# Second layer's context attention: one set of score products per key tile, and plainly multiplied keys

## What was changed

- The `score` products are gone. `score_t` moves from five steps later to the head of its own step. ScalarE copies its four banks to `weights_t` (eight slots in place of three), and the shift is added there, in SBUF, five steps later.
- The maximum is kept elementwise: VectorE folds each tile's scores into `highest` (two operations of 256 columns a head; one in a unit's first tile), folds that once a unit to 128 columns (`fold`), TensorE transposes it (`turned`), and one reduction over 4 x 128 gives the row maxima. `minima_out` and `minima_in` still go through DRAM.
- ScalarE copies the spread maxima into a PSUM bank (`spread`), from which VectorE reads them.
- All keys are plain products of four 512-column matmuls, with their bias added by ScalarE. The `pair` products, GpSimd's block sums and VectorE's joins are gone.
- The ring has two banks in place of three, and the `sums` products go to the second half of `attended`.

```diff
-    KEYS, VALUES, SLOTS = 13, 12, 3
+    KEYS, VALUES, SLOTS = 5, 12, 8
...
-        bank = [s.ps(f"bank{n}", [P, CH]) for n in range(3)]
+        bank = [s.ps(f"bank{n}", [P, CH]) for n in range(2)]
+        spread = s.ps("spread", [P, HG, P])
...
     def pe_step(n):
-            out = [("score", u, c)] * (u < NU) + [("key", u + 1, c)] * (u + 1 < NG) + pair_tiles(n)
-            values = value_tiles(n)
-            out += [("sums", u - 2)] * (c == 2 and u >= 2 and u - 2 not in TALLIED) + values[:len(values) - 1]
-            out += [("score_t", *divmod(n - NCH - 1, NCH))] * (0 <= n - NCH - 1 < NU * NCH) + values[-1:]
+            out = [("score_t", u, c)] * (u < NU) + [("sums", u - 2)] * (c == 2 and u >= 2 and u - 2 not in TALLIED)
+            out += [("key", u + 1, c)] * (u + 1 < NU) + value_tiles(n) + [("turned", u)] * (c == NCH - 1 and u < NU)
...
     def act_step(n):
-            out = [("key", u + 1, c)] * (u + 1 < NG) + [("first", t[1], t[2]) for t in pair_tiles(n) if t[0] == "pair_a"]
+            out = [("copy", u, c, r) for r in range(HG)] * (u < NU) + minima[:1] + [("spread", u - 1)] * (c == 1 and 1 <= u <= NU)
             values = value_tiles(n)
-            return minima[:1] + out + values[:len(values) - 1] + exps[:2] + values[-1:] + exps[2:] + minima[1:]
+            out += [("key", u + 1, c)] * (u + 1 < NU) + values[:len(values) - 1]
+            return out + exps[:2] + minima[1:] + values[-1:] + exps[2:]
...
     def dve_step(n):
-            out = [("max", u, c, r) for r in range(HG)] * (u < NU) + pair_tiles(n) + [("heads", u - 2)] * (c == 2 and u >= 2)
+            out = [("max", u, c)] * (u < NU) + [("fold", u)] * (c == NCH - 1 and u < NU) + [("heads", u - 2)] * (c == 2 and u >= 2)
...
+                    if what == "copy":
+                        n, r = u * NCH + t[2], t[3]
+                        act.wait_ge(scored_t, n * HG + r + 1)
...
+                        nc.scalar.copy(weights_t[:, n % SLOTS, r], score[r][:].rearrange("p (k q) -> p k q", q=P)).then_inc(copied, 1)
+                    elif what == "spread":
+                        act.wait_ge(shift_landed, 16 * (u + 1))
...
+                        nc.scalar.copy(spread[:], shift[:]).then_inc(shift_spread, 1)
...
                     elif what == "max":
-                        nc.vector.tensor_reduce(neg_max[:, e, r, c:c + 1], score[r][:], AX.X, ALU.max, negate=True).then_inc(maxed, 1)
...
+                        for r in range(HG):
+                            dve.wait_ge(copied, n * HG + r + 1)
+                            if c == 0:
+                                scores_t = weights_t[:, n % SLOTS, r].rearrange("p k q -> p (k q)")
+                                nc.vector.tensor_tensor(highest[:, r], scores_t[:, 0:HALF], score[r][:, HALF:], ALU.max).then_inc(maxed, 1)
+                            else:
+                                last = nc.vector.tensor_tensor(highest[:, r], highest[:, r], score[r][:, 0:HALF], ALU.max)
+                        if c:
+                            link(last)
+                            for r in range(HG):
+                                nc.vector.tensor_tensor(highest[:, r], highest[:, r], score[r][:, HALF:], ALU.max).then_inc(maxed, 1)
+                    elif what == "fold":
+                        dve.wait_ge(maxed, (u + 1) * NCH * HG)
+                        nc.vector.tensor_tensor(folded_max[:], highest[:, :, 0:P], highest[:, :, P:], ALU.max).then_inc(folded, 1)
                     elif what == "minima":
-                        nc.vector.tensor_reduce(row_min[:], neg_max[:, e], AX.X, ALU.min).then_inc(minima_set, 1)
+                        dve.wait_ge(full_d, ring.count(t))
+                        nc.vector.tensor_reduce(row_min[:], ring.bank(t)[:].rearrange("p (r k) -> p r k", k=P), AX.X, ALU.max, negate=True).then_inc(minima_set, 1)
...
                     elif what == "shift":
-                        dve.wait_ge(scored_t, n * HG + r + 1)
+                        dve.wait_ge(copied, n * HG + r + 1)
                         if c == 0 and r == 0:
-                            dve.wait_ge(shift_landed, 16 * (u + 1))
+                            dve.wait_ge(shift_spread, u + 1)
-                        nc.vector.tensor_tensor(weights_t[:, n % SLOTS, r], score[r][:].rearrange("p (k q) -> p k q", q=P),
-                                                shift[:, e, r, :].unsqueeze(1).broadcast_to([P, DC, P]), ALU.add).then_inc(shifted, 1)
+                        nc.vector.tensor_tensor(scores_t, scores_t, spread[:, r, :].unsqueeze(1).broadcast_to([P, DC, P]), ALU.add).then_inc(shifted, 1)
...
                     if what == "score_t":
+                        evicted(("key", u, c))
...
-                                if k == 0 and n + NCH + 1 < NU * NCH:
-                                    pe.wait_ge(maxed, (n + NCH + 1) * HG + r + 1)
+                                if k == 0 and n:
+                                    pe.wait_ge(maxed, (n - 1) * HG + r + 1)
...
+                    elif what == "turned":
+                        pe.wait_ge(folded, u + 1)
+                        for r in range(HG):
+                            last = nc.tensor.transpose(bank_t[:, r * P:(r + 1) * P], folded_max[:, r, :], ident[:])
```

More of the change, by code:

```diff
@@ L1380, in softmax_context @@
     SCALE = 1.0 / math.sqrt(HD)
-    KEYS, VALUES, SLOTS = 13, 12, 3
+    KEYS, VALUES, SLOTS = 5, 12, 8
     HALF = CH // 2
-    S1, S2, S3, S4 = range(4)
-    T1, T2, T3, T4 = range(4)
     with ExitStack() as ctx:
@@ L1395, in softmax_context @@
         ones = s.sb("ones", [P, P])
[L1396 to L1399, removed]
+        picked = weights_t[:, SLOTS - 2:].rearrange("p s r k q -> p (s r k q)").rearrange("p (b k d) -> p b k d", k=2, d=D)
+        highest, folded_max = s.sb("highest", [P, HG, HALF]), s.sb("folded_max", [P, HG, P])
         minima_dram = nc.dram_tensor("context_minima", (NU, HG, P), F32, kind="Internal").ap()
-        shift = s.sb("shift", [P, 2, HG, P])
+        shift = s.sb("shift", [P, HG, P])
         partial = s.sb("partial", [P, 2, HG, P])
@@ L1451, in value_tiles @@
             return [("value", u, c, h) for h in range(2)] * (j < 20) + [("value", u, c, 2)] * (20 <= j < 24)
[L1453 to L1480, removed]
         def last_value(u, c):
@@ L1522, in softmax_context @@
         dve_steps += [t for n in range(STEPS) for t in dve_step(n)] + [("output", B - 1)]
-        ring = SharedRing(bank, [t for t in pe_steps if t[0] not in ("score", "score_t", "attend")],
+        ring = SharedRing(bank, [t for t in pe_steps if t[0] not in ("score_t", "sums", "attend")],
                           {"a": full_a, "d": full_d}, {"a": out_a, "d": out_d},
@@ L1550, in load_context @@
                 def load_context(b, c):
-                    last = last_value(b * NG - 1, c) if (b * NG - 1, c) not in load_no else keys_made(b * NG - 1, c)
+                    last = last_value(b * NG - 1, c) if (b * NG - 1, c) not in load_no else ("key", b * NG - 1, c)
                     sp.wait_ge(ring.full_of(last), ring.count(last))
@@ L1561, in _ @@
                         load_one(k)
[L1562 to L1565, removed]
+                    b, c = divmod(n + 2 * NCH, NG * NCH)
+                    if 1 <= b < B and c < NCH:
+                        load_context(b, c)
                 for c, name in enumerate("qkvo"):
@@ L1583, in _ @@
                         routes.gather(pool, k, b, picked[:, b % 4, k], gathered[b % 2])
[L1584 to L1607, removed]
                 for n in range((NU - len(TALLIED)) * NCH):
                     u, c = divmod(n, NCH)
-                    if n >= 2 and n % 2 == 0 and (n - 2) // 2 < pair_no(NU // 2, 0):
-                        sum_context((n - 2) // 2)
                     pool.wait_ge(exped, (n + 1) * HG)
@@ L1628, in _ @@
                     what, u = t[0], t[1]
-                    if what == "exp":
+                    if what == "copy":
+                        n, r = u * NCH + t[2], t[3]
+                        act.wait_ge(scored_t, n * HG + r + 1)
+                        if r == 0 and n == SLOTS - 2:
+                            act.wait_ge(joined, B)
+                        if r == 0 and n >= SLOTS:
+                            act.wait_ge(attended_chunk, n - SLOTS + 1)
+                            act.wait_ge(summed, min(n - SLOTS + 1, TALLIED[0] * NCH))
+                        nc.scalar.copy(weights_t[:, n % SLOTS, r], score[r][:].rearrange("p (k q) -> p k q", q=P)).then_inc(copied, 1)
+                    elif what == "spread":
+                        act.wait_ge(shift_landed, 16 * (u + 1))
+                        if u:
+                            act.wait_ge(shifted, u * NCH * HG)
+                        nc.scalar.copy(spread[:], shift[:]).then_inc(shift_spread, 1)
+                    elif what == "exp":
                         n, r = u * NCH + t[2], t[3]
@@ L1632, in _ @@
```

(93 more changed lines are left out.)

40 lines of the change are left out of this document (6 added, 34 removed).

## What the kernel has to compute

```python
def _L1_xattn_ref(query, key, value, Wq, bq, Wk, bk, Wv, bv, Wo, bo):
    ...
    q = query @ Wq.T + bq
    k = key @ Wk.T + bk
    v = value @ Wv.T + bv
    q = q.reshape(B, T, NUM_HEADS, HEAD_DIM).transpose(0, 2, 1, 3)
    ...
    scores = jnp.einsum('bhtd,bhsd->bhts', q, k) * scale
    attn = jax.nn.softmax(scores, axis=-1)
    ctx = jnp.einsum('bhts,bhsd->bhtd', attn, v)
    ...
x = x + _L1_xattn_ref(_layernorm(x, axis=-1), ctx_1024, ctx_1024, L1_xattn_Wq, ...)
```

## The kernel as it stood

| what | value |
|---|---|
| time, median of 3 (lowest to highest) | 3946.37 us (3939.22 to 3950.7) |
| the profiled execution: time, span | 3932.24 us, 3930.3 us |
| granted TensorE clock, mean of the span | 0.989 of full speed |
| busy over the span: PE, DVE, ACT, POOL | 3826.5, 2304.9, 1210.3, 1296.6 us |
| busy from 2950 to 3100 us (150 us of this stage): PE, DVE, ACT, POOL | 150.00, 117.77, 46.30, 120.51 us |

### Profiler output for the unedited kernel

How to read it: one execution, slowest core, us unless ns; L and a number is a source line. 1 busy time by engine, 2 the same in 40 slices (tenths; PEclk the granted TensorE clock), 3 DMA queues, 4 the chain that set the end, 5 groups by cost and what they waited for, 6 DMA issues and landing times. The chain is left out here.

```text
span 3930.3 us, 76548 instructions
## 1 busy us (share of the span) xinstructions
PE 3826.5 (97%) x31486; PEld 2846.4 (72%) x31486; DVE 2304.9 (59%) x4840; ACT 1210.3 (31%) x3125; POOL 1296.6 (33%) x1085
## 2 busy tenths in 40 slices
PE   8999999999999999999999999999999999999997
PEld 5777777777777777867756556677777777777785
DVE  4555555555555555545554414577777777776557
ACT  3223223222222322224433221222332332333444
POOL 2020202011010202002222022477787777783222
PEclk9999999999999999999999999999999999999999
DMA  4111122212111212110131473112112112101100
GB/s 151 65 56 64 65 65 65 65 54 76 44 65 48 82 44 76 55 71 23 40 117 48 149 265 124 57 35 57 55 43 57 56 41 58 51 20 31 37 2 22
DMA packets 159845, 254.98 MB, mean 65 GB/s; under 512 B 28112, under 2 KB 66640, under 8 KB 157712
## 3 DMA queue, kind: packets, MB, share of 16 engines
q1 hardware_dynamic: 121872, 188.15, 14.6%
q0 software_dynamic: 13104, 47.98, 3.5%
q10 hardware_dynamic: 24528, 13.96, 1.9%
HBM read 216.97 MB, written 33.10 MB: 64 GB/s over the span
## 5 line engine op out<-in xcount | busy, mean ns | idle before, releaser
L581 PE MATMUL swishmax_attended<-swishmax_weights_t,swishmax_context 128*128 128x128 f32 x4096 | 520.1, 275 | 3.4 <-DVE swishmax_values_t L505 3.4
L581 PEld LDWEIGHTS swishmax_attended<-swishmax_weights_t,swishmax_context 128*128 128x128 f32 x4096 | 487.9, 192 | 3.8 <-issue 3.8
L1632 ACT ACTIVATE context_weights_t<-context_weights_t 128x512 f32<-128x512 f32 x512 | 304.5, 628 | 590.9 <-DVE context_weights_t L1702 587.8
L595 PE MATMUL swishmax_bank<-ahead_stream,ahead_w 128*128 128x512 f32 x1024 | 463.9, 596 | 6.7 <-DMA ahead_stream<-in_context_t_dram 6.7
L1621 POOL TENSOR_TENSOR context_partial<-context_partial,context_weights_t 128x512 f32<-128x512 f32 x300 | 382.2, 1274 | 174.4 <-ACT context_weights_t L1632 154.4
L435 ACT ACTIVATE swishmax_xes<-swishmax_score,swishmax_neg_max 128x512 f32<-128x512 f32 x256 | 177.1, 694 | 807.0 <-DVE swishmax_neg_max L470 807.0
L409 POOL TENSOR_TENSOR swishmax_values_t<-swishmax_pair 128x256 f32<-128x256 f32 x32 | 23.3, 728 | 1170.3 <-ACT swishmax_pair L452 1170.1
L1687 DVE TENSOR_REDUCE context_neg_max<-context_score 128x1 f32<-128x512 f32 x512 | 317.7, 682 | 132.3 <-PE context_score L1788 132.1
L581 PE MATMUL swishmax_attended<-swishmax_weights_t,swishmax_sides 128*128 128x128 f32 x3072 | 384.9, 275 | 0.0
L581 PEld LDWEIGHTS swishmax_attended<-swishmax_weights_t,swishmax_sides 128*128 128x128 f32 x3072 | 363.6, 192 | 0.0
L1702 DVE TENSOR_TENSOR context_weights_t<-context_score,context_shift 128x512 f32<-128x512 f32 x512 | 317.3, 681 | 61.2 <-PE context_score L1803 34.4
(11 more groups left out here) (399 smaller groups left out, 6438.1 us busy)
## 6 DMA issues: line engine op xcount, KB each, us to landing
ahead_stream<-in_context_t_dram SPq DMA_DIRECT2D x78, 1024.0 KB, 5.7
swishmax_context<-in_context_dram POOLq DMA_DIRECT2D x32, 1024.0 KB, 5.9
swishmax_down<-_L_xattn_value_down_dram SPq DMA_DIRECT2D x64, 256.0 KB, 4.9
swishmax_up<-in_L_xattn_value_up_dram SPq DMA_DIRECT2D x32, 512.0 KB, 6.0
ahead_values<-ahead_staged SPq DMA_DIRECT2D x14, 1024.0 KB, 9.6
context_values<-ahead_values SPq DMA_DIRECT2D x56, 256.0 KB
experts_w<-in_L_ffn_W_dram SPq DMA_DIRECT2D x16, 512.0 KB
context_shift<-context_minima ACTq DMA_DIRECT2D x32, 256.0 KB, 4.5
```

Of the source, the lines that this page charges most:

```text
L581: last = nc.tensor.matmul(product(i)[:, m, :], side(left, c, k, m), weights_t[:, n % 2, right, k, :], start=c == 0 and k == 0 and m == 0 a ...
L595: last = nc.tensor.matmul(bank_t[:], w_key[:, k, g * P:(g + 1) * P], context_t[:, c, k, :], start=k == 0, stop=k == DC - 1)
L1632: nc.scalar.activation(weights_t[:, n % SLOTS, r], weights_t[:, n % SLOTS, r], ACT.Exp).then_inc(exped, 1)
```

## Measured

The edit hardly moved the run time (-0.22%).

The changed kernel takes 3927.9 us (median of 16, 3918.38 to 3940.63) against 3940.45 us (median of 16, 3930.07 to 3950.7): a ratio of 0.9978, 95% interval 0.9968 to 0.9988, some 9 us faster. The profiled execution has a span of 3938.7 us, at the upper end of its runs, where the one before had 3930.3 us, at the lower end of its own. So the two traces are compared by the steps of the stage and not by their spans.

The account below looks back on a forecast made before the run. TensorE was taken as the bound, with 100 us counted as saved; a ScalarE and VectorE loop of about equal length leaves steps of about 8.8 us against 9.2, 53 us less in all: 3893 us, range 3845 to 3940.

Parts of the forecast that it names:

- a change within 0.3%: Whole kernel: the outcome class of a time within 0.3% of the kernel before, chance 0.11.
- TensorE's own balance: TensorE in this stage: score products removed, plain keys and transposes added; alone saves about 125 us, counted as 100 for overlap.
- plain keys: Key tiles on TensorE: 3.77 us a tile against 3.55 for the seven products, 25 us more over 112 steps.
- transposes: Running maxima transposed on TensorE: up to 1 us a unit, some 25 us.
- a loop of score copies, maxima, shifts, exponentials and next copies: Through ScalarE and VectorE: averages 8.3 to 8.5 us a step, against 8.4 us left on TensorE.
- its 0.4 us a step: Steps of the stage: from 9.2 to about 8.8 us, 0.4 us less over 128 steps, 53 us in all.
- the way to the other side: Spread maxima reach ScalarE late, holding up copies and key evictions in every unit: 3972 us; slower by over 0.3%, chance 0.10.
- the late fold: In the slower case, on TensorE: the transposes wait for a late fold of the maxima; no size of its own.
- steps of 9.4 us: Step length in the slower case, giving 3972 us for the kernel.

## Afterwards

### Why the prediction was wrong

The main cause of the measured outcome: the change takes some 75 to 95 us from TensorE's path, and gives most of it back because ScalarE, which now has to copy every score tile and evict every key tile, stands still in each of the 32 units until a 2 KB scattered write of the row maxima to DRAM has landed. From the issue of the write to the next issue behind the wait passed 8.4 to 11.8 us, 10.45 at the median, where a new step takes 7.5. With this wait taken away, and the maxima spread as much earlier (each unit shifted by the previous unit's maxima), the changed kernel took 3819.97 us, a ratio to the kernel before of 0.9728, where with the wait it is 0.9978. The same edit in the kernel before gave 0.9938. So the wait costs 2.5% (98 us) after the change and 0.6% (24 us) before it; the difference, some 74 us, is what the change made of it, and without the wait on either side the change is worth 1 - 0.9728 / 0.9938 = 2.1%, about 83 us, where it measured 9. The forecast was 53 us. The measured 3927.9 us lies in the range given (3845 to 3940), but the ratio of 0.9978 is a change within 0.3%, to which the prediction gave 0.11.

Point by point:

- TensorE's own balance was forecast as 100 us less, from 177 us of score products removed and 25 us each for plain keys and transposes added. This held. A unit's first step, in which nothing waits, fell from 8.82 to 7.53 us, and without the wait 96 steady steps fell by 70.7 us, 0.74 us each or 94 us over 128. (Against the kernel before, likewise without its wait, it is 57.1 us, or 76 over 128.) Plain keys took 3.81 us a tile, forecast 3.77, and the transposes 0.6 us a unit, forecast at most 1.
- The step that failed is the next one: what is given back. The sum had one term for it, a loop of score copies, maxima, shifts, exponentials and next copies, sized at 8.3 to 8.5 us and said to give back 47 us, and it put ScalarE's wait for the landing of the maxima at nothing. The loop's operations have the durations forecast (copies 599 ns, half maxima 421 ns, shifts 679 ns), but with the wait gone TensorE is busy for 8.31 us of a mean step of 819.4 / 96 = 8.54 us, so the loop and all other waits together give back at most 0.2 us a step. The wait that was left out costs 0.9 us a step ((904.9 - 819.4) / 96). The forecast reached its 0.4 us a step through a mechanism that hardly binds. (A fall of 0.4 us over 128 steps is also 51 us and not 53.)
- What does bind was named only as the way to the other side, with one chance in ten: maxima that reach ScalarE late and hold up copies and key evictions. That part is right, but the late fold that it put beside it is not there: in the 96 steps TensorE waited 3.4 us for folds, and ScalarE stood still 120.9 us, in 23 waits, for the write alone. The sentence gave steps of 9.4 us, and the steady steps are 904.9 / 96 = 9.43 us; no term was behind that number, so the agreement is luck. Nowhere does the prediction size the trip. The trace of the kernel before had its upper bound, 12.4 us from issue to issue in this timeline:

```profile
2805.66 0.38 ACTq L1642 DMA_DIRECT2D context_minima<-context_row_min  x1
...
2818.04 0.33 ACTq L1645 DMA_DIRECT2D context_shift<-context_minima  x1
```

  Set against a new step of 7.5 us in which ScalarE is needed again at once, this would have shown the stall. The position of the wait in ScalarE's order was in the diff as well, but counts for little: moved back behind the step's exponentials, it still left the kernel at 3902.57 us, a ratio of 0.993.
- That the time nevertheless fell, where steps of 9.4 us were said to give 3972, comes from the start: the first 16 steps of the stage took 155.5 us before and 138.1 after in the traces. The forecast treated them as the rest. TensorE was busy for 18.6 us less in them and stood still as long as before, so this is its own work: 22.9 us of the score products that were dropped are gone there, and so are 21.1 us of half-size block products, with which the kernel before began the second batch's keys; against them stand 16.4 us more of plain key tiles, 7.2 us more of the score products that stayed and used to come later, and 2.4 us of transposes. A wait of 6.8 us for GpSimd is gone too, but others took its place. In the two traces the whole stage is only 1.9 us shorter (1175.2 to 1173.3 us between its first and last score products); single executions of either kernel differ by 20 us, so the 9 us between the medians can't be placed more closely.
- Part of the loss is the clock. Behind its gaps TensorE ran at 0.50 of full speed in some units: in one of them it did a group of 32 score records in 2.05 us in place of 1.17, and a key tile in 4.88 in place of 3.70, together 2.1 us. But that was not in every unit. Over the 96 steady steps the mean granted clock was 0.975, and 1.00 once the wait was gone; that is at most 22 us of full clock, of the 85.5 us by which these steps differ. Idle time of TensorE is 50 us of them (71.8 against 21.4).

What stays open: with the wait gone, the third step of a unit still took 7.89 us in some units and up to 10.5 in others (units with extra products in that step left aside). It is long where ScalarE's copies of the second step's scores started late: 3.0 us after TensorE's records of them end in one of them, 10.37 us after the issue of the scattered write, and the semaphore events of the trace have TensorE's signal late and not ScalarE. In the first units of the second to seventh batch, the three whose signal came 3.0, 2.1 and 3.0 us after the records had third steps of 10.27, 9.41 and 10.34 us; the three with at most 0.6 us had 7.89. The same lateness stands in the trace of the changed kernel with its wait, as long after the write. So the write seems to cost time even where nobody waits for it, some 17 us of the 96 steps. No run leaves the write out, so this isn't shown.

### What to carry to other kernels

Before an engine is given work that others wait for at once, list what it already waits for in its own order, and how long: a wait that cost 24 us on an engine 31% busy cost 98 when its queue began to feed TensorE. A round trip through DRAM is to be sized against the new, shorter step, and its wait belongs on an engine whose queue feeds nobody soon; with the trip on SyncE the kernel took 3859.09 us, where it had 3927.9. Taking the previous round's data is a cheap way to measure what such a wait costs, as it leaves every instruction and transfer in place.

### What the runs showed of the hardware

A write of 2 KB in 512 pieces of four bytes let the next issue behind it go after 8.4 to 11.8 us on ScalarE's queue (median 10.45) and 7.8 to 10.1 us on SyncE's (8.6), while the spreading DMA that follows, which fills 256 KB, lands in 4.9 us at the median. The Trainium skill, page "DMA: Bandwidth & Descriptors", section "Anatomy of one DMA — SWDGE (gpsimd) path", says that DMA engines do not wait on semaphores and that a wait happens on the issuing sequencer before dispatch; in the kernel after ScalarE ended its last exponential at 2883.80 us and issued the dependent DMA at 2889.44, with nothing between them, which agrees. The same section puts a fixed cost of about 2.0 us on a DMA, for GpSimd's path; on the two queues measured here this small write in many pieces took four to five times that, and the measurement decides.

A stretch in which TensorE was busy for 3.06 of 4.40 us was followed by work at a granted clock of 0.50 (1.2 GHz), and what it did there took 2.1 us longer than in an undisturbed step.

TensorE's signal that the scores of a unit's second step are done came over 1 us late in 13 of 24 units without the wait, and up to 4.0 us late with it, each time 8 to 11.4 us after the issue of the scattered write. That the write is the cause is argued from the time alone.
